# A recommendation tower on one core: the turned quads of the one-hot stage one table later, and three of tile 2's first-layer blocks behind the last products

## The chip, the cores and the metric

The kernel runs on one core of one Trainium2 chip. The metric is the device time of one execution in microseconds (us), lower is better. A core has five engines that run side by side and meet only at semaphores: TensorE (PE; PEld is its weight load), VectorE (DVE), ScalarE (ACT), GpSimd (POOL) and SyncE (SP, which only issues transfers here).

## What is computed

Each of 512 samples has 26 table ids and a dense row of 128 numbers. The 26 looked-up rows and the dense row make 27 vectors; their 351 pairwise dot products, with the dense row behind them, go through three dense layers.

```python
e = jnp.stack([tbl_0[ids[:, 0]], ..., tbl_25[ids[:, 25]]], axis=1)     # (512, 26, 128)
all_emb = jnp.concatenate([bottom_output[:, None, :], e], axis=1)      # (512, 27, 128)
gram = jnp.einsum('bfd,bgd->bfg', all_emb, all_emb)
z = gram[:, _TRIU_I, _TRIU_J]                                          # 351 pairs
h = jnp.concatenate([z, r_bottom_output], axis=1)                      # 479 columns
h = jnp.maximum(h @ W_top1 + b_top1, 0.0)                              # 479 -> 512
h = jnp.maximum(h @ W_top2 + b_top2, 0.0)                              # 512 -> 256
y = h @ W_top3                                                         # 256 -> 1
```

## The kernel before

The batch is cut into 4 tiles of 128 samples (t = 0 to 3). Two ways bring rows of tables into `embT`, which holds all 27 vectors of each sample with the 128 numbers of a vector down the partitions.

**One-hot tables.** Ten tables of 1000 rows (and half of an eleventh, the late one) are loaded whole (`raw`, four buffers, issued by SP) and their rows are picked by TensorE. Table k needs: its ids spread over the partitions by TensorE (L561), copied out by ScalarE (`less`, L803 and L804), the table's high part by ScalarE (`hi`, L814), its low part by VectorE in two halves (`lo`, L692), and four 0/1 masks by VectorE (`pick`, L687, one for each quarter of the table's chunks). TensorE then runs four steps of four products of 512 columns (L446 and L448), one for each mask. The first two steps need the first half of `lo`, the last two the second half. A mask may be overwritten once TensorE is through with that step of the table before it. SP loads table k when both halves of `lo` of table k-4 are done.

**Gathered tables.** The other tables' rows are fetched by 62 indirect transfers that GpSimd issues one after the other (L398), one for each slot and tile, in the order of tiles and of quads: a quad is four slots of one tile (three in quad 0 of tiles 2 and 3). A step `q` followed by tile and quad (q33 is tile 3's last quad) has TensorE transpose a landed quad (L439) and ScalarE or VectorE copy it to `embT` (L640; L645 for the second half of the last one). GpSimd may issue a quad of tile t once the same quad of tile t-2 has been transposed.

**Everything behind.** g is a tile's dot products (`gram`, 128 small products, L496, into four banks), m copies them to `pairs` (L660, shared by VectorE and ScalarE), a is one of four blocks of the first layer (L505 for the dense row, four L509 for the pairs), b the second layer (L537), c the third (L544). l is the late table. For the last tile there are `zt` and `zh` (blocks' products with the dense row ahead of time), `z1` (first layer), `z2` (L612) and a last third layer (L619). f3 is a fill: three products with zeros of 512 columns, whose result nobody reads (L551).

**What sets the order.** The string `ORDER` is written out by hand. Every engine walks through it and does its own part of each step in that order, so an instruction that waits holds up all that stands behind it on its engine. `EARLY` is the number of blocks of tile 2's first layer that stand ahead of the last products (g3): their relu has a semaphore of its own (`s_h1early`). The relu of the rest (L823) stands on ScalarE inside the last tile's move, behind `RELU_AFTER = 10` of its 20 pieces, and waits for the last block (`s_h1mm`). The second layer of tile 2 (b2) needs all four relus, and `z1` needs all pieces of the last move from both engines. In the move of the last tile the first `HEAD = 8` pieces of each engine are done in two halves, the first of them when half of g3 is done.

Of the kernel before, what the change touches and what calls it, by code (L numbers as in the profile page):

```python
# [33 lines left out]
CHUNKS = 8  # L34
# [8 lines left out]
SPLITS = 3  # L43
AHEAD = 2
WARM = (4, 3, 3)
EARLY = 2
FILLS = 3
ONEHOT_TABLES = [f for f in range(NTAB) if VOCAB[f] == TROWS][:ONEHOT]
GATHER_TABLES = [f for f in range(NTAB) if f not in ONEHOT_TABLES]
# [58 lines left out]
def pair_place(a, b):  # L108
# [8 lines left out]


ORDER = """
    o0 o1 q00 o2 q01 o3 q02 o4 r0 q03 o5 q10 o6 q11 o7 o8 o9  # L120
    q12 q13 g0 m00 l0 m01 g1 m10 q20 q21 m11 q22 a00 a01 a02 q23 a03 g2 m2 b0 q30 a10 a11 a12 a13 c0 q31 b1 q32
    a20 a21 q33 c1 g3 m3 a22 a23 zt b2 f3 zh z1 z2 c2
"""


# [76 lines left out]
def turn(step, t, i):  # L202
    return TURNS.index((step, t, i))
# [7 lines left out]
def build(nc, bottom, ids, ids_onehot, tables, w1_pairs, w1_bottom, b1, w2, b2, w3, out):  # L211
    ctx = ExitStack()
    with ctx:
# [42 lines left out]
        def h1_at(t, n):  # L256
            return all_ps[:, H1_TAIL_BANK, n, :] if t == LAST - 1 and n >= EARLY else h1_ps[:, n, :]

# [155 lines left out]
        def _(pe):  # L414
# [98 lines left out]
            def layer1(t, n):  # L513
# [8 lines left out]
                last = layer1_pairs(h1_at(t, n), t, n)  # L522
                if t == LAST - 1 and n == EARLY - 1:
                    last.then_inc(s_h1early, 1)
# [46 lines left out]
            for step, t, i in STEPS:  # L571
# [21 lines left out]
                if step == "last_turned_bottom":  # L593
                    wait_turns(pe, len(TURNS) - 1)
                    pe.wait_ge(s_h1, N1 * (t - 1) + EARLY)
                    for n in range(2):
# [79 lines left out]
        @block.vector  # L676
        def _(dve):
            def one_hot(k, first, end):

                dve.wait_ge(s_less, k + 1)  # L680
                for c in range(first, end):
                    if k:
                        if c < CHUNKS // 2 - 1:
                            dve.wait_ge(s_picked, (k - 1) * (CHUNKS // 2 - 1) + c + 1)
                        else:
                            dve.wait_ge(s_turn, turn("onehot", 0, k - 1) + 1)
                    nc.vector.tensor_scalar(pick[:, c], idb[:, k % IDBS], rowid[:, c:c + 1], None,  # L687
                                            ALU.is_equal).then_inc(s_pick, 1)

            def low_parts(k, step):  # L690
                dve.wait_ge(s_hi, split_steps(k, step * CHUNKS // 4))
                nc.vector.tensor_tensor(half_chunks(lo[:, k % SPLITS], step), half_chunks(raw[:, k % RAWS], step),  # L692
                                        half_chunks(hi[:, k % SPLITS], step), ALU.subtract).then_inc(s_lo, 1)

            def late_one_hot(begin, end):

                k = FULL
                dve.wait_ge(s_less, k + 1)
                dve.wait_ge(s_turn, turn("onehot", 0, FULL - 1) + 1)
                for c in range(begin, end):  # L700
                    nc.vector.tensor_scalar(pick[:, c, :, 0:LATE_TILES * P], idb[:, k % IDBS, :, LATE_TILES * P:B], rowid[:, c:c + 1],
                                            None, ALU.is_equal).then_inc(s_pick, 1)

            def clear(first, end):
                for c in range(first, end):
                    nc.vector.memset(pairs[:, c, :], 0.0).then_inc(s_clear, 1)

            def pad(t):
                nc.vector.memset(embT[:, t * P:(t + 1) * P, NF:SLOT], 0.0).then_inc(s_pad, 1)

            nc.vector.memset(zeros[:], 0.0).then_inc(s_zeros, 1)
            nc.vector.memset(idval[:].bitcast(F32), 0.0).then_inc(s_idzero, 1)
            dve.wait_ge(s_ident, 1)
            def selectors(first, end):
                nc.vector.tensor_copy(sel[:, first:end, :],
                                      ident[:, first:end].unsqueeze(2).to_broadcast([P, end - first, TP])).then_inc(s_sel, 1)

            selectors(0, AHEAD + 1)
            dve.wait_ge(s_idrow, 16)
            dve.wait_ge(s_idzero, 1)  # L720
            nc.vector.tensor_copy(idval[0:ONEHOT].rearrange("o (t p) -> o t p", t=TILES),
                                  idrow[:].rearrange("o (p t) -> o t p", t=TILES)).then_inc(s_idval, 1)
            selectors(AHEAD + 1, ONEHOT)
            clear(0, PAIR_CHUNKS // 2)
            dve.wait_ge(s_rowid, 1)
            one_hot(0, 0, 2)
            low_parts(0, 0)
            one_hot(0, 2, 3)
            low_parts(0, 1)
            one_hot(0, 3, CHUNKS // 2)  # L730
            for step, t, i in STEPS:
                if step == "onehot" and i == 0:
                    one_hot(1, 0, 2)
                    low_parts(1, 0)
                    one_hot(1, 2, 3)
                    low_parts(1, 1)
                    one_hot(1, 3, CHUNKS // 2)
                elif step == "onehot" and i + 1 < FULL:
                    one_hot(i + 1, 0, 1)
                    low_parts(i + 1, 0)  # L740
                    one_hot(i + 1, 1, 2)
                    low_parts(i + 1, 1)
                    one_hot(i + 1, 2, CHUNKS // 2)
                elif step == "onehot" and FULL < ONEHOT:
                    low_parts(FULL, 0)
                    late_one_hot(0, 2)
                    low_parts(FULL, 1)
                    late_one_hot(2, CHUNKS // 2)
                if step in ("bottom", "onehot", "quad"):
                    n = turn(step, t, i)  # L750
                    if BY_DVE[n]:
                        dve.wait_ge(s_turn, n + 1)
                        move_turned(nc.vector.tensor_copy, n, step, t, i, s_turnD)
                if step == "gram" and t == 0:
                    pad(1)
                    clear(PAIR_CHUNKS // 2, PAIR_CHUNKS)
                    dve.wait_ge(s_clear, PAIR_CHUNKS)
                if step == "gram" and t == 1:
                    for later in range(2, TILES):
                        pad(later)  # L760
                if step == "move":
                    if t == LAST:
                        move_heads(dve, nc.vector.tensor_copy, DVE, s_headD)
                    dve.wait_ge(s_gram, t + 1)
                    for k, (s, n) in pieces_of(DVE, t, i):
                        if t == LAST and k == HEAD:
                            dve.wait_ge(s_headD, HEAD)
                        if s not in (0, 1):
                            dve.wait_ge(s_pairA, moved_of(SCALAR, t, s))
                        elif PLACED[n][3] is not None:  # L770
                            dve.wait_ge(s_pairD, moved(DVE, t) + BY_ENGINE[t][DVE].index((s, PLACED[n][3])) + 1)
                        move_pair(nc.vector.tensor_copy, t, n, s, s_pairD,
                                  slice(BANKS // 2 if t == LAST and k < HEAD else 0, BANKS))
                if step == "layer3" and t < LAST - 1:
                    dve.wait_ge(s_ymm, t + 1)
                    nc.vector.tensor_copy(y_place(t), h2_ps[0:1, N2, :].rearrange("o (s m) -> o s m", s=PACK)).then_inc(s_y, 1)
                if step == "last_layer1":
                    for n in range(0, N1, 2):
                        dve.wait_ge(s_last1mm, n + 1)
                        nc.vector.tensor_scalar(h1[:, t % 2, n, :], last1[n], b1s[:, n:n + 1], 0.0,  # L780
                                                ALU.add, ALU.max).then_inc(s_last1D, 1)
                if step == "last_layer2":
                    dve.wait_ge(s_last2mm, 1)
                    nc.vector.tensor_scalar(h2[:, t % 2, 0, :], last2[0], b2s[:, 0:1], 0.0,
                                            ALU.add, ALU.max).then_inc(s_last2D, 1)
                if step == "last_layer3":
                    dve.wait_ge(s_ymm, TILES)
                    nc.vector.tensor_copy(y_place(t), last3.rearrange("o (s m) -> o s m", s=PACK)).then_inc(s_y, 1)

        @block.scalar  # L790
        def _(act):
# [42 lines left out]
            for step, t, i in STEPS:  # L834
# [15 lines left out]
                if step == "move":  # L850
# [5 lines left out]
                    for k, (s, n) in pieces_of(SCALAR, t, i):  # L856
                        if t == LAST and k == HEAD:
                            act.wait_ge(s_headA, HEAD)
                        if t == LAST and k == RELU_AFTER:
                            relu1(t - 1, EARLY)  # L860
                        if s not in (2, 3):
# [5 lines left out]
                if step == "layer1" and i == N1 - 1 and t < LAST - 1:  # L867
                    relu1(t)
                if step == "layer1" and i == EARLY - 1 and t == LAST - 1:
                    relu1(t, 0, EARLY)  # L870
                if step == "layer2":
# [58 lines left out]
```

## Time and profile before

| | us |
|---|---|
| median of 3 runs (108.06 to 108.2) | 108.16 |
| the profiled execution's own time | 108.31 |
| its span, from the first to the last instruction | 106.5 |
| TensorE busy | 98.4 (92%) |
| TensorE weight loads busy | 84.0 (79%) |
| VectorE busy | 78.4 (74%) |
| ScalarE busy | 71.4 (67%) |
| GpSimd busy, all of it in the first 85 us | 64.1 (60%) |

Times below count from the start of the span. 1.8 us of the execution's own time lie outside the span. The granted clock of TensorE was 1.00 (2.4 GHz) in all of it.

### The profile page before, as it was taken

Reading aid. Unit: us, or ns where it says so; the run is one execution under the profiler, and the core shown is the slowest. Engines: PE = TensorE matmul, PEld = TensorE weight load, DVE = VectorE, ACT = ScalarE, POOL = GpSimd, SP = SyncE. Lnnn points to the kernel's source line nnn. Section 1 sums busy time; section 2 is a strip of 40 time slices with the busy share of each in tenths; the row PEclk is TensorE's granted clock in tenths of the full one; section 3 lists DMA queues with packets and bytes.
Section 4 is the critical chain, followed back from the end, with each engine's and each line's share of the span. In section 5 each row is a group of like instructions: output and inputs, shape, how many; then the busy total and the mean of one; then the engine's idle time right before and its main releaser. Section 6 shows DMA issues by size and latency. Waiting matters only on the chain.

```text
span 106.5 us, 2671 instructions
## 1 busy us (share of the span) xinstructions
PE 98.4 (92%) x1033; PEld 84.0 (79%) x1034; DVE 78.4 (74%) x177; ACT 71.4 (67%) x173; POOL 64.1 (60%) x69
## 2 busy tenths in 40 slices
PE   5969999599999999998999999799999979989992
PEld 1338768388888888887999989799997949988991
DVE  4799999929986999998998899904984222886211
ACT  4776599884989989674249859954994231898121
POOL 3778777777778778777777777777777700000000
PEclk9999999999999999999999999999999999999999
DMA  1699999996758397345422247122211110000000
GB/s 29 175 228 277 236 245 237 240 234 166 203 102 231 63 259 221 59 139 152 137 62 57 55 53 244 49 55 66 63 49 52 49 25 6 0 9 0 0 0 1
DMA packets 6087, 12.05 MB, mean 113 GB/s; under 512 B 2040, under 2 KB 3052, under 8 KB 6074
## 3 DMA queue, kind: packets, MB, share of 16 engines
q1 hardware_dynamic: 4068, 7.79, 27.4%
q0 software_dynamic: 1984, 4.07, 17.3%
q8 instruction: 8, 0.13, 0.5%
q14 instruction: 5, 0.04, 0.1%
q10 hardware_dynamic: 22, 0.02, 0.1%
HBM read 11.87 MB, written 0.00 MB: 112 GB/s over the span
## 4 chain that ended last, share of the span: by engine, by line
PE 47%; DVE 21%; DMA 9%; POOL 8%; issue 7%; ACT 5%; DVEq 0%
DVE pairs L660 10%; PE all_ps L509 9%; PE all_ps L446 8%; POOL emb L398 8%; PE all_ps L448 8%; DMA emb<-in_tbl,idx 7%; PE all_ps L537 6%; PE all_ps L496 5%; PE all_ps L439 4%; ACT pairs L660 4%; DVE pick L687 3%; DVE lo L692 3%; PE all_ps L505 2%; DMA idx<-in_ids 2%; PE all_ps L612 2%
## 5 line engine op out<-in xcount | busy, mean ns | idle before, releaser
L398 POOL DMA_INDIRECT emb<-in_tbl,idx x62 | 63.3, 1021 | 20.2 <-issue 18.3
L446 PE MATMUL all_ps<-pick,hi 125*128 125x512 f32 (+1 forms) x96 | 34.7, 371 | 1.3 <-issue 0.9
L448 PE MATMUL all_ps<-pick,lo 125*128 125x512 f32 (+1 forms) x96 | 34.0, 363 | 0.0
L687 DVE TENSOR_SCALAR pick<-idb,rowid 125x1024 fp32r<-125x1024 f32 x40 | 29.6, 769 | 4.1 <-PE all_ps L448 3.6
L660 ACT COPY pairs<-all_ps 27x128 f32<-27x128 f32 (+9 forms) x90 | 22.1, 246 | 11.4 <-PE all_ps L496 6.1
L660 DVE COPY pairs<-all_ps 27x128 f32<-27x128 f32 (+10 forms) x86 | 23.0, 268 | 8.3 <-PE all_ps L496 5.7
L446 PEld LDWEIGHTS all_ps<-pick,hi 125*128 125x128 f32 x96 | 18.1, 188 | 5.1 <-issue 1.9
L640 ACT COPY embT<-all_ps 128x512 f32<-128x512 f32 (+1 forms) x20 | 17.5, 933 | 6.2 <-PE all_ps L448 5.6
L448 PEld LDWEIGHTS all_ps<-pick,lo 125*128 125x128 f32 x96 | 18.1, 189 | 2.7
L509 PE MATMUL all_ps<-pairs,w1p 128*128 128x128 f32 x128 | 16.4, 275 | 0.0
L509 PEld LDWEIGHTS all_ps<-pairs,w1p 128*128 128x128 f32 x128 | 15.3, 192 | 0.0
L692 DVE TENSOR_TENSOR lo<-raw,hi 125x512 fp32r<-125x512 f32 x22 | 15.0, 680 | 0.2 <-ACT hi L814 0.2
L496 PEld LDWEIGHTS all_ps<-embT 128*59 128x59 f32 x512 | 14.3, 134 | 1.0 <-DVE embT L640 0.7
L496 PE MATMUL all_ps<-embT 128*59 128x54 f32 x512 | 14.8, 218 | 0.3 <-DVE embT L640 0.2
L814 ACT CAST hi<-raw 125x1024 fp32r<-125x1024 f32 (+1 forms) x13 | 11.9, 922 | 3.5 <-DMA raw<-in_tbl 3.5
L439 PE MATMUL all_ps<-ident,emb 128*128 128x128 f32 x62 | 9.4, 277 | 2.7 <-DMA emb<-in_tbl,idx 1.4
L439 PEld LDWEIGHTS all_ps<-ident,emb 128*128 128x128 f32 x62 | 7.0, 141 | 4.8 <-DMA emb<-in_tbl,idx 2.2
L640 DVE COPY embT<-all_ps 128x512 f32<-128x512 f32 (+2 forms) x7 | 4.5, 647 | 4.9 <-PE all_ps L439 4.8
L803 ACT COPY idb<-all_ps 125x512 f32<-125x512 f32 x11 | 6.6, 598 | 0.4 <-PE all_ps L561 0.4
L804 ACT ACTIVATE idb<-all_ps 125x512 f32<-125x512 f32 x11 | 6.7, 609 | 0.0
L537 PE MATMUL all_ps<-h,w2s 128*128 128x128 f32 x48 | 6.2, 281 | 0.4 <-ACT h L823 0.3
L537 PEld LDWEIGHTS all_ps<-h,w2s 128*128 128x128 f32 x48 | 5.6, 191 | 0.9 <-ACT h L823 0.8
(43 smaller groups left out, 53.8 us busy)
## 6 DMA issues: line engine op xcount, KB each, us to landing
raw<-in_tbl SPq DMA_DIRECT2D x10, 448.0 KB
w1p<-in_w_pairs SPq DMA_DIRECT2D x4, 256.0 KB
emb<-in_tbl,idx POOLq DMA_INDIRECT x62, 4.3
raw<-in_tbl SPq DMA_DIRECT2D x10, 52.0 KB
w2s<-in_w SPq DMA_DIRECT2D x1, 512.0 KB
raw<-in_tbl SPq DMA_DIRECT2D x2, 224.0 KB
bot<-in_bottom SPq DMA_DIRECT2D x1, 256.0 KB, 9.0
w1b<-in_w_bottom SPq DMA_DIRECT2D x1, 256.0 KB
```

What stands on the lines that cost most here:

```text
L398: pool.indirect_dma_start(emb[:, t % 2, slot - FIRST_GATHERED, :], None, tables[f], bass.IndirectOffsetOnAxis(ap=idx[:, t, f:f + 1], axis= ...
L439: last = nc.tensor.transpose(all_ps[:, bank, k, :], emb[:, t % 2, slot - FIRST_GATHERED, :], ident[:])
L446: nc.tensor.matmul(acc, hi[:, k % SPLITS, chunk, :], pick[:, c, half, first:end], start=(c + half == 0), stop=False)
L448: last = nc.tensor.matmul(acc, lo[:, k % SPLITS, chunk, :], pick[:, c, half, first:end], start=False, stop=(chunk == CHUNKS - 1))
L496: last = nc.tensor.matmul(product_banks(t)[left * SLOT:left * SLOT + PAIR_ROWS, m // IN_BANK, at:at + PAIR * NF], two.rearrange("p b s -> ...
L509: last = nc.tensor.matmul(acc, w1p[:, c, n * P:(n + 1) * P], pairs[:, c, t * P:(t + 1) * P], start=False, stop=(c == PAIR_CHUNKS - 1))
L537: last = nc.tensor.matmul(h2_ps[:, n, :], w2s[:, k, n * P:(n + 1) * P], h1[:, t % 2, k, :], start=(k == 0), stop=(k == N1 - 1))
L640: copy(dst, src).then_inc(done, 1)
L660: copy(dst.rearrange("p g (k m) -> p g k m", k=BANKS)[:, :, banks], src.rearrange("p k m g -> p g k m")[:, :, banks]).then_inc(done, 1)
L687: nc.vector.tensor_scalar(pick[:, c], idb[:, k % IDBS], rowid[:, c:c + 1], None, ALU.is_equal).then_inc(s_pick, 1)
L692: nc.vector.tensor_tensor(half_chunks(lo[:, k % SPLITS], step), half_chunks(raw[:, k % RAWS], step), half_chunks(hi[:, k % SPLITS], step), ...
L814: nc.scalar.copy(split_chunks(hi[:, k % SPLITS], k, step), split_chunks(raw[:, k % RAWS], k, step)).then_inc(s_hi, 1)
```

## The change

Three edits. The quads q00 to q11 of the one-hot stage stand one table or more later in the order (with them q03 moves behind table 6, q10 behind 7, q11 behind 8). VectorE makes the third mask of each table ahead of the second half of `lo`, not behind it. Of tile 2's first-layer blocks only a20 stays ahead of the last quad and the last products; a21 joins a22 and a23 behind g3 (`EARLY = 1`), and the three zero products f3 go.

```diff
-EARLY = 2
+EARLY = 1
@@ ORDER
-    o0 o1 q00 o2 q01 o3 q02 o4 r0 q03 o5 q10 o6 q11 o7 o8 o9
+    o0 o1 o2 q00 o3 q01 o4 r0 o5 q02 o6 q03 o7 q10 o8 q11 o9
     q12 q13 g0 m00 l0 m01 g1 m10 q20 q21 m11 q22 a00 a01 a02 q23 a03 g2 m2 b0 q30 a10 a11 a12 a13 c0 q31 b1 q32
-    a20 a21 q33 c1 g3 m3 a22 a23 zt b2 f3 zh z1 z2 c2
+    a20 q33 c1 g3 m3 a21 a22 a23 zt b2 zh z1 z2 c2
@@ vector engine, in the loop over the steps
                     one_hot(i + 1, 0, 1)
                     low_parts(i + 1, 0)
-                    one_hot(i + 1, 1, 2)
+                    one_hot(i + 1, 1, 3)
                     low_parts(i + 1, 1)
-                    one_hot(i + 1, 2, CHUNKS // 2)
+                    one_hot(i + 1, 3, CHUNKS // 2)
```

The late table's masks change in the same way (`late_one_hot(0, 3)` and `(3, 4)`).

On TensorE, in the one-hot stage, q01 with its wait for GpSimd's gather stood ahead of the spread of ids and the first products of table 3:

```order
L439 MATMUL all_ps<-ident,emb 128x128 [waits s_gather_0_1]
L439 MATMUL all_ps<-ident,emb 128x128 x3
L561 MATMUL all_ps<-idval,sel 125x512 [waits s_sel,s_less] x2
L446 MATMUL all_ps<-pick,hi 128x512 [waits s_pick,s_lo]
L448 MATMUL all_ps<-pick,lo 128x512
```

Now q00 stands there, which was behind table 1, and q01 is behind table 3:

```order
L439 MATMUL all_ps<-ident,emb 128x128 [waits s_gather_0_0]
L439 MATMUL all_ps<-ident,emb 128x128 x3
L561 MATMUL all_ps<-idval,sel 125x512 [waits s_sel,s_less] x2
L446 MATMUL all_ps<-pick,hi 128x512 [waits s_pick,s_lo]
L448 MATMUL all_ps<-pick,lo 128x512
```

So table 3 waits for quad 0 of tile 0 where it waited for quad 1, whose gathers are issued later.

On TensorE, around the last quad (L439 with `s_gather_3_3`), the piece of the difference; L505 and L509 x4 are one block:

```order
 L505 MATMUL all_ps<-botT,w1b 128x128 [waits s_h1,s_pairA,s_pairD]
 L509 MATMUL all_ps<-pairs,w1p 128x128 x4
-L505 MATMUL all_ps<-botT,w1b 128x128
-L509 MATMUL all_ps<-pairs,w1p 128x128 x4
 L439 MATMUL all_ps<-ident,emb 128x128 [waits s_turnD,s_gather_3_3]
 L439 MATMUL all_ps<-ident,emb 128x128 x3
```

One block fewer stands ahead of the last quad. And on TensorE behind the last products, down to `z1` (the L505 that waits for `s_pairA,s_pairD`):

```order
 L505 MATMUL all_ps<-botT,w1b 128x128
 L509 MATMUL all_ps<-pairs,w1p 128x128 x4
+L505 MATMUL all_ps<-botT,w1b 128x128
+L509 MATMUL all_ps<-pairs,w1p 128x128 x4
 L505 MATMUL all_ps<-botT,w1b 128x128 [waits s_h1,s_turnA,s_turnD]
 L505 MATMUL all_ps<-botT,w1b 128x128
 L537 MATMUL all_ps<-h,w2s 128x128 [waits s_y,s_h2,s_h1]
 L537 MATMUL all_ps<-h,w2s 128x128 x7
-L551 MATMUL all_ps<-zeros 128x512 x3
 L505 MATMUL all_ps<-botT,w1b 128x128 [waits s_h1]
 L505 MATMUL all_ps<-botT,w1b 128x128 [waits s_pairA,s_pairD]
```

A third block stands ahead of the second layer, and the zeros between that layer and `z1` are gone. On ScalarE, in the last tile's move, the relu that waits for the last of these blocks keeps its place among the pieces (L660) and has three blocks to do where it had two:

```order
 L660 COPY pairs<-all_ps 16x4x32 [waits s_pairA]
 L823 ACTIVATE h<-all_ps,b1s 128x128 [waits s_h1mm]
-L823 ACTIVATE h<-all_ps,b1s 128x128
+L823 ACTIVATE h<-all_ps,b1s 128x128 x2
 L660 COPY pairs<-all_ps 20x4x32 [waits s_pairA] x2
 L660 COPY pairs<-all_ps 24x4x32 [waits s_pairA] x2
```

Behind the relu stand ten pieces, as before.

## Rows read from the trace of the kernel before

**Rows 1.** Waits, whole span: engine, line, releaser: us in total, times, longest.

```profile
POOL emb L398 <- issue: 18.3, 60, 0.3
```

**Rows 2.** Timeline, GpSimd: start, us, what, [idle before]; last gathers of q13, q22, q23, q33.

```profile
45.62 1.02 POOL L398 DMA_INDIRECT emb<-in_tbl,idx  x1 [0.30 <-issue]
...
60.23 0.94 POOL L398 DMA_INDIRECT emb<-in_tbl,idx  x1 [0.30 <-issue]
...
65.23 0.94 POOL L398 DMA_INDIRECT emb<-in_tbl,idx  x1 [0.30 <-issue]
...
83.95 0.94 POOL L398 DMA_INDIRECT emb<-in_tbl,idx  x1 [0.30 <-issue]
```

**Rows 3.** Gathers' time from issue to landing, for the one issued at 83.95.

```profile
DMA to landing us min/median/max: 2.5/2.5/2.5
```

**Rows 4.** Timeline, TensorE: the transposes of q22, q23 and q33.

```profile
63.25 0.63 PE L439 MATMUL all_ps<-ident,emb 128*128 128x128 f32 x4 [0.20 <-DMA emb<-in_tbl,idx]
...
67.83 0.63 PE L439 MATMUL all_ps<-ident,emb 128*128 128x128 f32 x4 [0.60 <-DVE pairs L660]
...
86.57 0.63 PE L439 MATMUL all_ps<-ident,emb 128*128 128x128 f32 x4 [0.58 <-issue]
```

**Rows 5.** Timeline, TensorE: table 2 between q00 and q01, and q12 with q13.

```profile
16.09 0.48 PE L446 MATMUL all_ps<-pick,hi 125*128 125x512 f32 x1
...
21.20 0.66 PE L439 MATMUL all_ps<-ident,emb 128*128 128x128 f32 x4 [1.21 <-DMA emb<-in_tbl,idx]
...
49.77 1.04 PE L439 MATMUL all_ps<-ident,emb 128*128 128x128 f32 x8
```

**Rows 6.** Timeline, VectorE: masks that waited, the late table's masks, the first pieces.

```profile
23.34 0.75 DVE L687 TENSOR_SCALAR pick<-idb,rowid 125x1024 fp32r<-125x1024 f32 x1 [2.02 <-PE all_ps L448]
...
32.84 0.75 DVE L687 TENSOR_SCALAR pick<-idb,rowid 125x1024 fp32r<-125x1024 f32 x1 [1.34 <-PE all_ps L448]
...
50.04 0.88 DVE L701 TENSOR_SCALAR pick<-idb,rowid 125x512 fp32r<-125x512 f32 x2 [0.30 <-PE all_ps L448]
...
54.71 6.19 DVE L660 COPY pairs<-all_ps 27x128 f32<-27x128 f32 x20
```

**Rows 7.** Timeline, TensorE: start of a20 and of a21, g3, start of a22.

```profile
83.60 0.39 PE L505 MATMUL all_ps<-botT,w1b 128*128 128x128 f32 x2
...
84.72 0.39 PE L505 MATMUL all_ps<-botT,w1b 128*128 128x128 f32 x2
...
87.97 3.68 PE L496 MATMUL all_ps<-embT 128*59 128x54 f32 x128 [0.24 <-DVE embT L640]
91.58 0.49 PE L505 MATMUL all_ps<-botT,w1b 128*128 128x128 f32 x2
```

**Rows 8.** Timeline, TensorE: last of a23, then b2.

```profile
93.02 1.06 PE L509 MATMUL all_ps<-pairs,w1p 128*128 128x128 f32 x8
...
94.81 2.05 PE L537 MATMUL all_ps<-h,w2s 128*128 128x128 f32 x16 [0.28 <-ACT h L823]
```

**Rows 9.** Timeline, ScalarE, last tile: pieces, relu of a22 and a23, last ten pieces.

```profile
89.95 4.15 ACT L660 COPY pairs<-all_ps 27x64 f32<-27x64 f32 x18 [2.33 <-PE all_ps L496]
94.13 0.62 ACT L823 ACTIVATE h<-all_ps,b1s 128x128 f32<-128x128 f32 x2
94.78 2.79 ACT L660 COPY pairs<-all_ps 20x128 f32<-20x128 f32 x10
```

**Rows 10.** Timeline: VectorE's pieces of the last tile, ScalarE's four relus of tile 1.

```profile
89.95 7.65 DVE L660 COPY pairs<-all_ps 27x64 f32<-27x64 f32 x28 [1.82 <-PE all_ps L496]
...
80.08 1.14 ACT L823 ACTIVATE h<-all_ps,b1s 128x128 f32<-128x128 f32 x4 [0.28 <-PE all_ps L509]
```

**Rows 11.** Gathers by form: busy us, mean ns | idle; 25 to 50 us, then 55 to 85.

```profile
L398 POOL DMA_INDIRECT emb<-in_tbl,idx x19 | 19.9, 1050 | 5.8 <-issue 5.8
...
L398 POOL DMA_INDIRECT emb<-in_tbl,idx x24 | 22.6, 944 | 7.3 <-issue 7.3
```

**Rows 12.** Busy us (x) of PE, PEld, DVE, ACT, POOL; granted clock; DMA share, GB/s.

```profile
85.00:87.00 2.00, 1.42 (x13) 1.23 (x12) 0.00 (x0) 0.62 (x2) 0.00 (x0) 1.00 0.14 33
```

More of the change, by code:

```diff
@@ L740, in _ @@
                     low_parts(i + 1, 0)
-                    one_hot(i + 1, 1, 2)
+                    one_hot(i + 1, 1, 3)
                     low_parts(i + 1, 1)
-                    one_hot(i + 1, 2, CHUNKS // 2)
+                    one_hot(i + 1, 3, CHUNKS // 2)
                 elif step == "onehot" and FULL < ONEHOT:
                     low_parts(FULL, 0)
-                    late_one_hot(0, 2)
+                    late_one_hot(0, 3)
                     low_parts(FULL, 1)
-                    late_one_hot(2, CHUNKS // 2)
+                    late_one_hot(3, CHUNKS // 2)
                 if step in ("bottom", "onehot", "quad"):
```

## The prediction

> **What bounds the kernel now.** TensorE is busy 92% of the span, which invites the thought that whatever it saves early is won at the end. I read the waits first, then GpSimd's timeline, then TensorE's at each quad. GpSimd never waits for anything but its own issue: 60 gaps of 0.3 us [rows 1]. So its 62 gathers are one unbroken train, whose end nobody upstream sets. Now lay the landing of a quad beside its transposes. The last gather of q33 was issued at 83.95 and landed 2.5 us later [rows 2, 3], that is at 86.45; q33's transposes began at 86.57 after 0.58 us of idle TensorE, put down to "issue" [rows 4]. With the same 2.6 us or so, q22 (60.23) lands at 62.8 to 63.2 and began at 63.25; q23 (65.23) lands at 67.8 and began at 67.83 [rows 2, 4]. The row of q23 names VectorE's pieces as its releaser, but the same distance to the gather in all three says that it is the gather. So there are three gates set by GpSimd: 63.2, 67.8 and 86.5. The last of them sets g3 (87.97 [rows 7]), and behind g3 the end is set by the move of its products: VectorE's pieces end at 89.95 + 7.65 = 97.60, ScalarE's at 94.78 + 2.79 = 97.57 [rows 9, 10], and `z1` starts there.
>
> **The one-hot stage.** Moving quads adds and removes no instruction, and the exchange of the third mask and the second half of `lo` has the same five or six instructions ahead of each TensorE step's need. What can go is waiting. TensorE stood 1.21 us ahead of q01 for the gather's landing [rows 5]. Behind table 2 there is now q00, which has landed by then. Table 2 starts when table 1 ends, about 0.7 us before the 16.09 of now, as q00 was in between; it ends near 19.1; q00 and the spread of ids (0.4 and 0.5) let table 3 begin near 20.0, where it began at 22.16. VectorE's wait of 2.02 us at 23.34 goes with that, since it waited for table 3's first step, and of the 1.34 us at 32.84 [rows 6] most goes, since the dense row and q03 stood together ahead of table 5 and q03 has left. VectorE then runs nearly without a gap, and the late masks start about 2.5 us before the 50.04 of now. The masks' order could cost something: the third mask must wait for TensorE's third step of the table before, with the `lo` behind it queued on VectorE, and SP's load of the table four later behind that. SP's loads go out up to one mask later, 0.7 us, against a lead of some 4 us. I take 0, with 0 to 0.7 us of delay in the stage as the bounds.
>
> Then comes q13: its last gather, issued at 45.62, lands at 48.2 [rows 2, 3], so TensorE is held there until 48.2, where the two quads started at 49.77 [rows 5] and q13 about 0.5 later. g0 and the first pieces (54.71 [rows 6]) come 2.0 to 2.2 us earlier. That is the gain of the stage.
>
> **Where it goes.** It meets q22 at 63.2. TensorE is through with g1, q20 and q21 at about 60.8 and waits some 2.4 us; after a00 to a02 it waits for q23 at 67.8. From there to q33 it was busy without a pause worth the name, and it starts at the same moment as before. What the stage gives on the path is 0, unless it shortens the train itself. The train: a gather took 1050 ns from 25 to 50 us, while VectorE makes masks and `lo`, and 944 ns later [rows 11]. The masks end 2.1 to 2.5 us earlier, so two more gathers have the short time (-0.2 us), and about 3.4 us of idle VectorE are filled, so two or three have the long one (+0.3 us). Taken as 0. Bounds: 19 gathers x 106 ns = 2.0 us if all contention in that stretch went, and as much per gather again the other way for the three or four that ran in gaps, +0.4 us.
>
> A rule of the Trainium skill bears on that row. "GPSIMD Engine Reference", section 1, says that GpSimd shares its SBUF interfaces with VectorE and contends with its two-port and two-input instructions. By that, the mask (one input, two ports) and `lo` (two inputs) both slow a gather, and as their number doesn't change the sum would stay; the trace agrees as far as 1050 against 944 ns goes.
>
> **Ahead of the last quad.** a21 took 84.72 - 83.60 = 1.12 us [rows 7]. Without it TensorE is free at 84.88 and waits for the gate at 86.5, 1.7 us instead of 0.6. Nothing is gained: what hid the missing block was GpSimd's train. ScalarE's early relu is one block shorter and was done before it was needed.
>
> **Behind the last products.** g3 ends and the blocks begin at 91.58 [rows 7], as before. Two blocks ended at 93.02 + 1.06 = 94.08 [rows 8]; three end at 94.08 + 1.12 = 95.20. ScalarE comes to the relu at 89.95 + 4.15 = 94.10 [rows 9]. So far it had no wait there, as the blocks had ended 0.02 us before. Now it stands until 95.20, **1.10 us**, with ten pieces of the last move queued behind it. The relu of three blocks takes a third instruction: four took 1.14 us, two 0.62 [rows 9, 10], so 0.26 each, **+0.26**. ScalarE's last pieces start at 94.78 + 1.36 = 96.14 and end at 96.14 + 2.79 = 98.93. VectorE is done at 97.60 as before. `z1` waits for both: from 97.60 to 98.93, **+1.33 us**. TensorE itself: b2 starts at 96.2 behind the relus, not 94.81, takes about 2 us and is followed by `zh`: 98.4, still ahead of 98.93. The zeros (three products, 0.65 us by their place between 96.7 and 97.34) were in TensorE's own wait and cost nothing, so taking them away gives 0. From `z1` on nothing changes.
>
> Sum against the profiled execution: 0 (stage) + 0 (a21 ahead of q33) + 1.33 (ScalarE's relu and pieces) + 0 (zeros) = +1.33, 108.31 -> 109.64. The median of the runs lies 0.15 below the profiled one: 108.16 + 1.33 = 109.49, say **109.5 us**.
>
> **Rivals.** (A) The forecast: the tail costs 1.33, the stage's gain is swallowed by the train. With +-0.5 us for the train's phase against VectorE it gives 108.9 to 110.0. (B) The train itself gets shorter, but by less than the tail costs. For it: gathers differ by up to 106 ns with what VectorE does beside them, and that pattern is all new. At 40% of the 2.0 us bound, -0.8: 108.7; down to about 108. (C) The other side, faster: the train's end moves up by more than 1.33 + 0.2 us, the point from which it decides. That takes 1.55 of the 2.0 us that the stretch holds [rows 11]. The blocks ahead of q33 follow easily, as TensorE has 1.7 us of slack there. All 2.0 us would give 107.5. Against it: as many masks and `lo` are made as before, beside the same gathers. (D) TensorE's clock falls. It is 1.00 throughout, also in the stretch with 1.42 of 2 us busy [rows 12], and it survived 1.21 us of idleness at 20 us [rows 5]. New are 2.4 us of idleness near 61, 1.7 us near 85, and some 0.6 us on either side of b2. A fall from 2.4 to 1.2 GHz after the first would be partly covered by 1.7 us of slack ahead of q33. After the second it would at most double g3 (3.6 us) and the three blocks (3.3 us), of which ScalarE and VectorE's own pieces hide part: +2 to +4, 111.5 to 113.5. A rule of the Trainium skill speaks against the change here: "TensorE: Matmul & The Clock Gate", part 1, has the array throttled by default and released by activity, so that taking real or zero work out of the waits risks the clock. By it the time could be that of D; the granted clock of 1.00 in [rows 12] with 0.58 us idle does not show it.
>
> **How the numbers follow.** A 72%, B 12%, C 7%, D 6%, and 3% for a costlier tail (ScalarE's pieces slowed, 110.2 and above). The range of 108.4 to 110.2 holds A and most of B and leaves out C, D and the rest. What a measurement of this kernel can tell from no change is about 0.2%, 0.22 us, that is 107.94 to 108.38. Faster: C and none else, 0.06. Same: the far end of B and the near end of C, 0.06. Slower: 0.88.
>
> **What would show it.** Right: q33's transposes at 86.5 +-0.4 with 1.5 us or more of idle TensorE ahead; 2 us of idleness ahead of q22; the first pieces at 52.6; g3 at 88.0; a wait of 1.1 us of ScalarE's L823 for L509; ScalarE's last ten pieces ending 1.3 us behind VectorE's. Wrong: q33 not within 2.6 us of the last gather's issue, or that issue well ahead of 83.9 (C, B); a granted clock under 1.00 (D); ScalarE's relu without a wait.

## The result and the profile after

| | before | after |
|---|---|---|
| median of 11 runs each, us | 108.28 | 109.08 |
| ratio, with its 95% interval | | 1.0086 (1.0062 to 1.0109) |
| the profiled execution's own time | 108.31 | 109.08 |
| its span | 106.5 | 107.3 |

The changed kernel is 0.9% slower. The forecast was 1.2% (109.5 us, range 108.4 to 110.2). The direction and the mechanism of the loss were as forecast; four steps missed, and the section on why names them. A ratio leaves out executions that took over 1.5% longer than the fastest one of their kernel, so that those in which TensorE's clock fell (they come up below) are left out for the kernel before, the stage alone, the quads alone and q13 behind g0, and counted for the changed kernel and for one gather less.

First the train of gathers. GpSimd's timeline of the changed kernel around the end of the masks, and its last gather (start, us, what, [idle before]):

```profile
48.18 1.15 POOL L398 DMA_INDIRECT emb<-in_tbl,idx  x1 [0.30 <-issue]
49.63 1.09 POOL L398 DMA_INDIRECT emb<-in_tbl,idx  x1 [0.30 <-issue]
51.02 0.94 POOL L398 DMA_INDIRECT emb<-in_tbl,idx  x1 [0.31 <-issue]
52.27 0.95 POOL L398 DMA_INDIRECT emb<-in_tbl,idx  x1 [0.30 <-issue]
...
83.48 0.94 POOL L398 DMA_INDIRECT emb<-in_tbl,idx  x1 [0.30 <-issue]
```

The last gather is issued at 83.48, 0.47 us ahead of the 83.95 of [rows 2]. The rows show where that comes from. The gather at 51.02 took 0.94. The same gather of the kernel before was:

```profile
50.95 1.49 POOL L398 DMA_INDIRECT emb<-in_tbl,idx  x1 [0.30 <-PE all_ps L439]
52.74 0.94 POOL L398 DMA_INDIRECT emb<-in_tbl,idx  x1 [0.30 <-issue]
```

One gather that ran beside the last masks took 0.55 us more there. Up to it the two trains are level to 0.07 us (50.95 and 51.02), and behind it they keep their distance. These are two executions. In the traces of all kernels the last gather of the old stage went out at 83.83 and 83.95, and that of the new stage (in the one kernel with a gather less, 1.25 us added) between 83.30 and 83.80. So the train did get shorter, by anything from nothing to 0.65 us. The tail alone, with the old stage, has the long gather again: 1.49 us at 53.33, beside its last masks.

TensorE's timeline of the changed kernel, at the gates of [rows 4] and from g3 to `z1` (the first layer of the last tile):

```profile
49.96 0.63 PE L439 MATMUL all_ps<-ident,emb 128*128 128x128 f32 x4 [2.12 <-DMA emb<-in_tbl,idx]
...
63.00 0.63 PE L439 MATMUL all_ps<-ident,emb 128*128 128x128 f32 x4 [0.26 <-DVE pairs L660]
...
67.38 0.63 PE L439 MATMUL all_ps<-ident,emb 128*128 128x128 f32 x4 [0.41 <-DVE pairs L660]
...
86.04 0.63 PE L439 MATMUL all_ps<-ident,emb 128*128 128x128 f32 x4 [1.44 <-issue]
...
87.41 3.68 PE L496 MATMUL all_ps<-embT 128*59 128x54 f32 x128 [0.22 <-DVE embT L640]
...
95.61 2.05 PE L537 MATMUL all_ps<-h,w2s 128*128 128x128 f32 x16 [0.53 <-ACT h L823]
97.49 0.39 PE L505 MATMUL all_ps<-botT,w1b 128*128 128x128 f32 x2
98.52 0.46 PE L505 MATMUL all_ps<-botT,w1b 128*128 128x128 f32 x2 [0.64 <-ACT pairs L660]
98.82 3.74 PE L509 MATMUL all_ps<-pairs,w1p 128*128 128x128 f32 x32
```

q33 starts 2.56 us behind the issue of the last gather, as before (2.62), with 1.44 us of idle TensorE ahead of it where there was 0.58: a21 is gone from there and nothing else came. The stretch from g3 to the first L509 of `z1` lasts 98.82 - 87.41 = 11.41 us. Before it was 98.01 - 87.97 = 10.04 (the 98.01 is this row of the kernel before):

```profile
98.01 3.74 PE L509 MATMUL all_ps<-pairs,w1p 128*128 128x128 f32 x32
```

So the tail costs 1.37, the train gives back 0.56 at g3, and 0.81 is left: the span's 0.8.

The two other engines in that stretch, from ScalarE's and VectorE's timelines of the changed kernel:

```profile
89.39 4.16 ACT L660 COPY pairs<-all_ps 27x64 f32<-27x64 f32 x18 [2.30 <-PE all_ps L496]
94.67 0.88 ACT L823 ACTIVATE h<-all_ps,b1s 128x128 f32<-128x128 f32 x3 [1.12 <-PE all_ps L509]
95.58 2.80 ACT L660 COPY pairs<-all_ps 20x128 f32<-20x128 f32 x10
```

```profile
89.39 7.65 DVE L660 COPY pairs<-all_ps 27x64 f32<-27x64 f32 x28 [1.79 <-PE all_ps L496]
```

ScalarE stands 1.12 us ahead of the relu, waiting for the third block, and has a third relu to do (0.88 where two took 0.62). Its pieces end at 98.38, VectorE's at 97.04: 1.34 us apart, where [rows 9, 10] had 0.03.

### The profile page after: what moved, and what is told of

The parts are those of the page before. It is cut to its first block, busy times and chain, and to the rows that moved or that the text cites. A ratio compares the mean times of both kernels' runs of the same rounds, so it can differ in the third digit from the quotient of the medians.

```text
span 107.3 us, 2666 instructions
## 1 busy us (share of the span) xinstructions
PE 97.0 (90%) x1031; PEld 83.6 (78%) x1031; DVE 78.2 (73%) x177; ACT 71.2 (66%) x173; POOL 63.6 (59%) x69
## 4 chain that ended last, share of the span: by engine, by line
PE 32%; POOL 31%; issue 12%; DVE 12%; DMA 6%; ACT 4%; DVEq 0%
POOL emb L398 31%; PE all_ps L509 11%; PE all_ps L496 10%; DVE pairs L660 10%; DMA emb<-in_tbl,idx 4%; PE all_ps L537 4%; ACT pairs L660 2%; PE all_ps L505 2%; PE all_ps L439 2%; ACT h L823 2%; DMA idx<-in_ids 2%; PE all_ps L612 2%; DVE embT L709 1%; DVE embT L640 1%; PE all_ps L544 0%
## 5 line engine op out<-in xcount | busy, mean ns | idle before, releaser
L660 DVE COPY pairs<-all_ps 27x128 f32<-27x128 f32 (+10 forms) x86 | 23.0, 267 | 10.4 <-PE all_ps L496 7.8
L660 ACT COPY pairs<-all_ps 27x128 f32<-27x128 f32 (+9 forms) x90 | 22.1, 246 | 11.4 <-PE all_ps L496 9.3
L509 PE MATMUL all_ps<-pairs,w1p 128*128 128x128 f32 x128 | 16.4, 275 | 0.0
L509 PEld LDWEIGHTS all_ps<-pairs,w1p 128*128 128x128 f32 x128 | 15.3, 192 | 0.0
L439 PE MATMUL all_ps<-ident,emb 128*128 128x128 f32 x62 | 9.5, 276 | 4.2 <-DMA emb<-in_tbl,idx 2.1
L439 PEld LDWEIGHTS all_ps<-ident,emb 128*128 128x128 f32 x62 | 7.1, 141 | 6.0 <-issue 5.2
L505 PE MATMUL all_ps<-botT,w1b 128*128 128x128 f32 x32 | 6.2, 280 | 0.6 <-ACT pairs L660 0.6
```

What stands on the lines that cost most here:

```text
L439: last = nc.tensor.transpose(all_ps[:, bank, k, :], emb[:, t % 2, slot - FIRST_GATHERED, :], ident[:])
L509: last = nc.tensor.matmul(acc, w1p[:, c, n * P:(n + 1) * P], pairs[:, c, t * P:(t + 1) * P], start=False, stop=(c == PAIR_CHUNKS - 1))
L660: copy(dst.rearrange("p g (k m) -> p g k m", k=BANKS)[:, :, banks], src.rearrange("p k m g -> p g k m")[:, :, banks]).then_inc(done, 1)
```

## The experiments

All ratios are to the kernel before, run on the same chip in the same job.

### The tail alone, and the stage alone

```diff
-EARLY = 2
+EARLY = 1
-    a20 a21 q33 c1 g3 m3 a22 a23 zt b2 f3 zh z1 z2 c2
+    a20 q33 c1 g3 m3 a21 a22 a23 zt b2 zh z1 z2 c2
```

> Kernel before with the tail of the change alone (a21 behind the last products, EARLY = 1, no zeros); the one-hot stage as before. Theory (ScalarE's relu waits for the third block with ten pieces queued behind it): g3 where it was, about 88.0; a wait of 1.1 us of ScalarE's L823 for L509 and a third relu of 0.26; ScalarE's last pieces end 1.3 us behind VectorE's; time +1.3 us against before, ratio 1.012. Rival (the loss of the whole change comes from the new stage, the tail is neutral): ratio 1.000.

Measured: ratio 1.0121 (1.0075 to 1.0167). ScalarE's timeline of this kernel:

```profile
95.62 0.88 ACT L823 ACTIVATE h<-all_ps,b1s 128x128 f32<-128x128 f32 x3 [1.11 <-PE all_ps L509]
96.53 2.80 ACT L660 COPY pairs<-all_ps 20x128 f32<-20x128 f32 x10
```

The wait of 1.11 us and the third relu are there. g3 began at 88.36, not 88.0: in this execution the granted clock was 0.50 from 22 to 25 us, behind a wait of 1.99 us for q01 (more on this below), and TensorE, late from there on, reached q33 at 87.02 with no wait, behind a last gather of 83.83. From g3 to the first L509 of `z1` it is 99.77 - 88.36 = 11.41 us, the same as in the changed kernel. By the traces the tail alone (1.37) is more than the whole loss (0.8); the intervals of the two ratios overlap.

The other half, the new lines for quads and masks with the old tail:

```diff
-    o0 o1 q00 o2 q01 o3 q02 o4 r0 q03 o5 q10 o6 q11 o7 o8 o9
+    o0 o1 o2 q00 o3 q01 o4 r0 o5 q02 o6 q03 o7 q10 o8 q11 o9
-                    one_hot(i + 1, 1, 2)
+                    one_hot(i + 1, 1, 3)
```

> The new one-hot stage (quads and masks) with the tail of before. Theory (GpSimd's train of gathers sets the last quad, and it ends 0.5 us earlier because the gather at 51 us no longer runs beside masks): last gather issued at about 83.5, q33 at 86.0 to 86.1, -0.5 us, ratio 0.995. Rival 1 (the 2 us that the stage saves on TensorE reach the end): ratio 0.981. Rival 2 (the train's shift is chance and the stage gives nothing): ratio 1.000.

Measured: ratio 0.9979 (0.9941 to 1.0016). GpSimd's last gather and TensorE's q33:

```profile
83.41 0.95 POOL L398 DMA_INDIRECT emb<-in_tbl,idx  x1 [0.30 <-issue]
```

```profile
85.99 0.63 PE L439 MATMUL all_ps<-ident,emb 128*128 128x128 f32 x4 [0.37 <-issue]
```

The trace has what the theory said, 83.41 and 85.99, and a span of 105.9 against 106.5. The 2 us of rival 1 don't reach the end. The interval of the ratio alone can't tell -0.5% from nothing. Of 12 executions six lie between 107.62 and 107.87, one at 106.75, and five between 108.69 and 108.84. Over all 12 the mean is 108.07, against 108.11 for the kernel before. The gap of 1 us is taken up below.

### The relu four pieces later

```diff
-RELU_AFTER = 10
+RELU_AFTER = 14
```

> The changed kernel with the relu of the three blocks four pieces further back in ScalarE's last move (RELU_AFTER = 14). Theory: ScalarE reaches it at 94.7, when the blocks are done, and doesn't wait; its pieces end at 97.3, VectorE's at 97.0, and TensorE's own b2 and zh (through at 97.7) set z1: -0.8 us against the changed kernel, ratio to before 1.000 +-0.003. Rival (the loss is TensorE's third block or the missing zeros, not ScalarE's wait): as the changed kernel, ratio 1.008.

Measured: ratio 1.0022 (0.9999 to 1.0046), all 12 executions between 107.97 and 108.36. ScalarE and then TensorE:

```profile
94.76 0.88 ACT L823 ACTIVATE h<-all_ps,b1s 128x128 f32<-128x128 f32 x3
95.67 1.67 ACT L660 COPY pairs<-all_ps 12x128 f32<-12x128 f32 x6
```

```profile
95.70 2.05 PE L537 MATMUL all_ps<-h,w2s 128*128 128x128 f32 x16 [0.57 <-ACT h L823]
97.58 0.61 PE L505 MATMUL all_ps<-botT,w1b 128*128 128x128 f32 x4
98.03 3.74 PE L509 MATMUL all_ps<-pairs,w1p 128*128 128x128 f32 x32
```

ScalarE no longer waits, its pieces end at 97.34, and `z1` follows `zh` with no gap: TensorE's b2 is the bound. From g3 (87.46) it is 10.57 us, 0.84 less than in the changed kernel with the same three blocks, and zeros still absent. So what sets `z1` in the changed kernel is ScalarE's wait in front of queued pieces. Of the 1.37 us, 0.84 go by placing the relu where its data is ready; 0.53 would stay without that wait: b2 starts 8.2 us behind g3's start and not 6.8, as it needs the third block's relu, and now TensorE sets `z1`.

### One gather less

The changed kernel without the gather of q33's last slot; that vector of tile 3 is then another table row, and all else is done. (TensorE's wait for q33 counts one transfer less, which the cut below leaves out.)

```diff
                     for slot in quad_slots(t, q):
+                        if (t, q) == LAST_QUAD and slot == NF - 1:
+                            continue
```

> The changed kernel without the gather of the last slot of q33 (that slot holds tile 1's row, so this vector of tile 3 is another table row): GpSimd's train is one gather of 1.25 us shorter, nothing else changes. Theory (q33 is gated by the train, TensorE has 1.44 us of slack there): -1.25 us against the changed kernel, ratio to before 0.997. Rival (TensorE or a copy gates q33): no change against the changed kernel, 1.008.

TensorE's timeline: a20's pairs, q33, g3, and the first L509 of `z1` (the lines' numbers are two higher here):

```profile
83.48 1.06 PE L511 MATMUL all_ps<-pairs,w1p 128*128 128x128 f32 x8
84.79 0.63 PE L441 MATMUL all_ps<-ident,emb 128*128 128x128 f32 x4 [0.25 <-issue]
...
86.16 3.68 PE L498 MATMUL all_ps<-embT 128*59 128x54 f32 x128 [0.22 <-DVE embT L642]
...
97.57 3.74 PE L511 MATMUL all_ps<-pairs,w1p 128*128 128x128 f32 x32
```

q33, g3 and `z1` are all 1.25 us earlier than in the changed kernel, exactly one gather. The train is the gate. The ratio came out at 1.0051 (1.0008 to 1.0093), not 0.997: eight of 12 executions are at 107.65 to 107.93, 1.2 us under the changed kernel's median as expected, and four at 108.87 to 109.18. Only 0.25 us of TensorE's slack is left here.

### The gap of 1 us: the granted clock

In some profiled executions TensorE's clock fell for some 3 us. These are stretches of the kernel with the later relu (busy us (x) of PE, PEld, DVE, ACT, POOL; granted clock; DMA share, GB/s):

```profile
48.00:50.00 2.00, 0.00 (x0) 0.00 (x0) 2.00 (x6) 0.18 (x1) 1.39 (x2) 1.00 0.59 200
50.00:51.00 1.00, 0.87 (x10) 0.73 (x12) 0.94 (x3) 0.21 (x1) 0.84 (x1) 0.82 0.25 66
51.00:52.00 1.00, 1.00 (x26) 1.00 (x24) 0.89 (x3) 0.52 (x1) 0.85 (x1) 0.50 0.28 78
...
54.00:55.00 1.00, 1.00 (x42) 1.00 (x40) 0.00 (x0) 0.00 (x0) 0.69 (x2) 0.98 0.23 66
```

TensorE had waited 2.15 us for q13, and then ran at 0.50, 1.2 GHz, for about 3 us; g0 took 5.20 us instead of 3.68:

```profile
50.13 0.63 PE L439 MATMUL all_ps<-ident,emb 128*128 128x128 f32 x4 [2.15 <-DMA emb<-in_tbl,idx]
50.69 5.20 PE L496 MATMUL all_ps<-embT 128*59 128x54 f32 x128
```

The Trainium skill, "TensorE: Matmul & The Clock Gate", part 1, says that the array is throttled by default and that activity releases it; the trace agrees, with 1.00 before the wait, 0.50 behind it and 0.98 from 54 us on. It doesn't happen each time: the changed kernel's own profile has the wait of 2.12 us at 49.96 and stays at 1.00.

What such a fall costs depends on the slack ahead of q33. Here TensorE was 1.7 us behind the changed kernel at g1 (59.84 against 58.15), and level with it at g3:

```profile
85.22 1.06 PE L509 MATMUL all_ps<-pairs,w1p 128*128 128x128 f32 x8
86.11 0.61 PE L439 MATMUL all_ps<-ident,emb 128*128 128x128 f32 x4
...
87.46 3.68 PE L496 MATMUL all_ps<-embT 128*59 128x54 f32 x128 [0.21 <-DVE embT L640]
```

g3 at 87.46, against 87.41 with a full clock. The 11 executions of the changed kernel say the same. In four of them the mean granted clock was 0.984; their spans are 107.1, 107.3, 107.4 and 107.9. The seven at 1.000 have 106.4 to 107.6. With a21 ahead of q33 the slack is 0.37 us, and the same fall shows as the second group of the stage alone: each of its five executions has a mean granted clock of 0.984, each of the other seven 1.000. With one gather less the slack is 0.25, and the four of the upper group have 0.984, the eight others 1.000.

The kernel before has it too. In the jobs of the experiments 10 of its 82 executions had 0.984; they took 109.44 to 110.25, where the other 72 took 107.15 to 108.69. The tail alone, with the same one-hot stage, shows where such a fall can come from: the wait for q01, with the slack of 0.58 us ahead of q33 too small to cover it.

The quads alone, a profile of which fell into such an execution, show it directly:

```diff
-    o0 o1 q00 o2 q01 o3 q02 o4 r0 q03 o5 q10 o6 q11 o7 o8 o9
+    o0 o1 o2 q00 o3 q01 o4 r0 o5 q02 o6 q03 o7 q10 o8 q11 o9
```

> Kernel before with the quads of the stage one table later alone (masks and tail as before). Theory (the wait ahead of table 3 and the late masks' 2.5 us come from the quads' places, the masks' order does next to nothing): late masks at 47.5 to 47.8, q13 at about 50.0 held by the gather, last gather issued at 83.5 +-0.2, time as the stage alone, -0.5 us or ratio 0.995 to 0.998. Rival (the masks' order carries it): late masks at 49 or later and last gather at 83.9.

```profile
50.12 0.63 PE L439 MATMUL all_ps<-ident,emb 128*128 128x128 f32 x4 [2.12 <-DMA emb<-in_tbl,idx]
50.68 5.24 PE L496 MATMUL all_ps<-embT 128*59 128x54 f32 x128
...
86.36 1.06 PE L509 MATMUL all_ps<-pairs,w1p 128*128 128x128 f32 x8
87.25 0.60 PE L439 MATMUL all_ps<-ident,emb 128*128 128x128 f32 x4
```

a21 ends at 87.25 and q33 follows with no wait, 1.26 us behind the stage alone's 85.99. The late masks began at 47.67, so the quads' places make TensorE's and VectorE's head start, as expected. The last gather was at 83.74, just over the 83.7 of the expectation. Seven of ten times are 108.64 to 109.11, all with a clock of 0.984; the ratio of the three others, 0.9926 (0.9882 to 0.9971), says little.

### The masks alone

```diff
-                    one_hot(i + 1, 1, 2)
+                    one_hot(i + 1, 1, 3)
                     low_parts(i + 1, 1)
```

> Kernel before with the third mask ahead of the second half of lo alone (quads and tail as before). Theory (it does next to nothing by itself): TensorE still waits 1.2 to 2 us for q01, late masks at 50.0 +-0.3 where the clock is full throughout, last gather at 83.9 +-0.2, ratio 1.000 +-0.003. Rival (it frees VectorE or slows the table loads): late masks more than 0.5 us off 50.0.

Measured: ratio 0.9975 (0.9940 to 1.0009). This one missed in the trace. The last gather went out at 83.07, 0.88 us ahead of before, where I had written 83.9 +-0.2. Yet q33 began only at 86.95:

```profile
83.07 0.95 POOL L398 DMA_INDIRECT emb<-in_tbl,idx  x1 [0.30 <-issue]
```

```profile
21.93 0.66 PE L439 MATMUL all_ps<-ident,emb 128*128 128x128 f32 x4 [1.74 <-DMA emb<-in_tbl,idx]
...
86.06 1.06 PE L509 MATMUL all_ps<-pairs,w1p 128*128 128x128 f32 x8
86.95 0.60 PE L439 MATMUL all_ps<-ident,emb 128*128 128x128 f32 x4
```

Here q01 landed at 21.9, not 21.2, with the clock at 1.00 throughout, and a TensorE that was late from there on reached q33 after its gather. So in the kernel before two bounds lie within 0.6 us of each other, the train and TensorE's own chain from q01. In these single traces the order of the masks shortens the train more (0.88 us) than the quads' places do (0.21) or both together (0.47); why, no run shows, and executions of one and the same stage differ by up to 0.5 us. The quads' places give TensorE the head start that lets a shorter train be used.

### The weights' loads earlier, and the zeros back

q13's last gather took 4.2 us to land in the changed kernel (45.65 to 49.9). SP's last load of the pairs' weights and the dense row's weights behind it, 256 KB each, went out just ahead of it; in the kernel before the second of them went out at 47.74. SyncE's timeline of the changed kernel:

```profile
45.09 0.33 SPq L372 DMA_DIRECT2D w1p<-in_w_pairs  x1
45.46 0.44 SPq L373 DMA_DIRECT2D w1b<-in_w_bottom  x1
```

The edit lets both go one table earlier, at 40.82 and 41.20:


```diff
-                sp.wait_ge(s_turn, turn("onehot", 0, FULL - PAIR_CHUNKS - 1 + c) + 1)
+                sp.wait_ge(s_turn, turn("onehot", 0, FULL - PAIR_CHUNKS - 2 + c) + 1)
```

> The changed kernel with each of SP's four loads of the pairs' weights (256 KB) released one table earlier. In the changed kernel q13's last gather took 4.2 us to land, not 2.6, and held TensorE until 49.96. Theory: it shared the DMA engines with the last of these loads; with them out of the way it lands in 2.6 to 3 us, q13 starts at 48.3 to 48.7, tile 0's first pieces at 52.6 to 53.0 and not 54.3, and TensorE waits at q22 (63.0) and q23 instead: time unchanged against the changed kernel, ratio to before 1.008 +-0.003. Rival 1 (the stage's lost 1.7 us is what the end lacks): -1.5 us or so, 0.994. Rival 2 (the landing is slow for another reason): q13 still at 49.9, time unchanged.

Measured: ratio 1.0131 (1.0090 to 1.0172). TensorE at q13 and q22, VectorE's first pieces:

```profile
48.11 0.63 PE L439 MATMUL all_ps<-ident,emb 128*128 128x128 f32 x4 [0.43 <-DMA emb<-in_tbl,idx]
...
63.67 0.63 PE L439 MATMUL all_ps<-ident,emb 128*128 128x128 f32 x4 [2.78 <-DMA emb<-in_tbl,idx]
```

```profile
52.47 3.72 DVE L660 COPY pairs<-all_ps 27x128 f32<-27x128 f32 x12 [0.38 <-PE all_ps L496]
```

q13 is at 48.11 and the first pieces at 52.47, 1.8 us ahead of the changed kernel. The collision with the two loads was the cause of the slow landing. And the end has none of it: the profiled execution's span is 107.2 against 107.3. The ratio lies above the expected 1.005 to 1.011; one of the six executions took 110.23, with a clock of 0.969. TensorE waits 2.78 us at q22. This is the picture that I had drawn for the change itself, and it confirms that the gates swallow what the stage gives. The clock fell behind that wait too (0.50 at 66 to 68), again covered ahead of q33.

But the gate moved as well. GpSimd's last gather of q22 and SyncE's load of the second layer's weights (512 KB), which waits for the end of g1:

```profile
59.58 0.94 POOL L398 DMA_INDIRECT emb<-in_tbl,idx  x1 [0.31 <-issue]
...
60.02 0.39 SPq L376 DMA_DIRECT2D w2s<-in_w  x1
```

q22's transposes began 4.1 us behind that issue, in the kernel before 3.0 (63.25 against 60.23), where the load went out at 62.18. With the earlier g1 the load came earlier too and stood beside the gather, as the two loads had at q13. No run moved this load, so that it slowed the gather is argued here, not shown.

The three zero products back in the changed kernel:

```diff
-    a20 q33 c1 g3 m3 a21 a22 a23 zt b2 zh z1 z2 c2
+    a20 q33 c1 g3 m3 a21 a22 a23 zt b2 f3 zh z1 z2 c2
```

> The changed kernel with the three zero products back between b2 and zh. Theory (they stand in TensorE's wait for ScalarE's pieces, 0.64 us): 0 against the changed kernel, the wait ahead of z1 gone and z1 at the same time, ratio to before 1.008. Rival (without them the array is slower in z1, so that they were worth something): faster than the changed kernel by 0.3 us or more.

Measured: ratio 1.0101 (1.0066 to 1.0137), and from g3 to the first L509 of `z1` 99.23 - 87.82 = 11.41 us, to the hundredth as without them. They cost and give nothing.

### A version that beats both

g0 doesn't need q13. With the new stage, the old tail, and q13 behind g0:

```diff
-    q12 q13 g0 m00 l0 m01 g1 m10 q20 q21 m11 q22 ...
+    q12 g0 q13 m00 l0 m01 g1 m10 q20 q21 m11 q22 ...
```

> The new one-hot stage with the tail of before, as in the run of the stage alone, and q13 behind g0, which doesn't need it; TensorE no longer waits 2.1 us for its landing. Theory: part of the executions of the stage alone (108.7 to 108.8 against 107.6 to 107.9) are those in which the granted clock fell to 1.2 GHz after that wait, and only 0.4 us of slack ahead of q33 covered the loss. Without the wait all executions are at about 107.7, ratio 0.997 or below, unless the wait that now appears ahead of q22 (2 us) makes the clock fall there. Rival (the spread has nothing to do with that wait): two groups 1.1 us apart as before, about half and half.

> The kernel with q13 behind g0 once more, beside the one with zeros, to compare them on one chip and to confirm the gain over the kernel before. Theory: ratio 0.9955 +-0.003, with a few executions at 108.7 and above where the clock fell. Rival (the earlier figure was chance): 0.998 or more.

Measured: ratio 0.9955 (0.9930 to 0.9979), and again 0.9962 (0.9927 to 0.9996); medians 107.74 and 107.72. Six times of 24 are 108.69 and more, all with a clock under 1.00, against five of 12 for the stage alone. That points the way of the theory, but the numbers are small, and TensorE now waits 1.5 us for q22 instead. Over all executions the means are 108.04 and 107.96, against 108.19 and 108.30 for the kernel before, 0.1% and 0.3% less.

Six zero products ahead of q22 in that kernel:

```diff
-    ... q20 q21 m11 q22 ...
+    ... q20 q21 f2 m11 q22 ...
```

> The kernel with q13 behind g0, and six zero products (1.3 us by three of them in 0.65) behind q21, where TensorE waited 1.5 us or more for q22's gather. Theory (what is left of slow executions there comes from the granted clock falling after that wait): no execution above 108.2, median 107.7 or below, ratio 0.995. Rival (the rest of the slow executions has another cause): still 2 or 3 of 12 above 108.6, median as without the zeros.

Measured: ratio 0.9959 (0.9930 to 0.9989), median 107.67, one time of 12 above 108.1 (109.04) where its twin had three. The expectation of none failed, and one against three of 12 doesn't settle whether the zeros hold the clock. Nor did they fill the wait: in this kernel's trace TensorE still stood 1.66 us ahead of q22, which began at 64.30, 4.3 us behind its last gather's issue at 60.04, with the 512 KB load let go at 60.48. At full clock the stage alone has a median of 107.66, and q13 behind g0 107.71 and 107.68. So at full clock the gain is, as far as these runs can tell, that of the new stage with the old tail; what q13's place adds could only lie in how often the clock falls, and that is open.

## Why the prediction was right, and where not

- **The tail, +1.33: right.** 1.12 us of wait (forecast 1.10), 0.26 for the relu (0.26), pieces 1.34 us behind VectorE's. The tail alone, the later relu and the stretch of 11.41 us in four kernels show it as the cause.
- **a21 ahead of q33 hidden by the train: right.** 1.44 us of idle TensorE, and one gather less moved q33 by 1.25 us.
- **The zeros at nothing: right**, shown by putting them back.
- **"What the stage gives on the path is 0": mis-sized, it was -0.5.** I had set +0.3 for filled gaps against -0.2 for two gathers out of the masks' reach. Measured -0.47 at the last gather, all of it in one gather, 1.49 against 0.94 us. My bounds of -2.0 and +0.4 held it. From 25 to 50 us the mean gather didn't get shorter (1059 ns against 1050); the gain came behind it. Rival B's mechanism was thus at work beside the forecast, at a smaller size than its -0.8.
- **The stage on VectorE: right.** The late masks began at 47.52, 2.5 us earlier, as forecast.
- **"q13 ... is held there until 48.2 ... g0 and the first pieces come 2.0 to 2.2 us earlier": wrong.** They came 0.4 us earlier (54.31 against 54.71). I took the landing time of the kernel before, 2.6 us, for a gather that in the new order went out beside two loads of 256 KB whose release had moved with the tables. It took 4.2. Of a moved step I had counted what it issues, and not what waits for it on SP. The end did not depend on it, and so TensorE's wait ahead of q22 was 0.26 and not 2.4 us; the waiting lay at q13.
- **"The same distance to the gather in all three": misread.** By the rows it was 2.60 us at q23, 2.62 at q33 and 3.02 at q22, and in the other kernels q22 began up to 4.3 us behind its gather. By the rows above, q22's gate seems to hang on what SP loads beside it as well as on the train. The last gate, which decides, was read rightly.
- **Rival D, the clock: the chance was wrong, the price was set for another place.** I gave it 6% and 2 to 4 us, for a fall near the last products. The clock fell in four of 11 executions, and their mean is 0.3 us above that of the other seven. In the traces that caught a fall under the new stage it came behind q13 or q22, and with the moved block the slack of 1.4 us ahead of q33 covers most of it, as the prediction had said of a fall after its first wait. Nor is it new with the change: I had read 1.00 from one trace, and the kernel before falls in some executions too, at about 1.7 us each.

## What to carry to other kernels

Before you give a saving to the end, look for a train that never waits, here one engine issuing gathers: it passes on nothing from upstream. When you move work behind an instruction that another engine waits for, ask what is queued behind that wait; a relu standing among the pieces of a move costs nothing where its data is ready and 1.1 us a block later. A transfer's landing time belongs to the order in which it was measured: in a new order list what is released beside it. And take a clock read from one trace for that execution only, before you price a change against it.

## What was not expected of the hardware

- TensorE's granted clock fell to 0.50 after waits of about 2 us, but only in some executions of one and the same kernel (4 of 11 of the changed kernel, 10 of 82 of the kernel before); a fall lasted some 3 us and put TensorE 1.7 us behind.
- A gather's issue on GpSimd took 0.94 us when VectorE made no masks, 0.96 to 1.02 beside most of them, and single ones up to 1.49. With two of VectorE's instructions per table exchanged, and the same instructions in all, the train of 62 gathers ended 0.88 us earlier in the one trace taken; among traces of one and the same stage the end varied by 0.5 us.
- A gather of 128 rows landed 2.5 to 2.6 us behind its issue at the ends of q33 and, before, of q13, and 4.2 us behind it beside two loads of 256 KB; with those loads moved, q13 began 2.6 us behind it.
